# Transformer layer on eight cores: first norm's deviations one row further ahead, the gates cut into five parts, chunk loads moved into the output stage

## The edit

The deviation (`act_rstd1`) of tile i of the first norm is now issued on ScalarE one tile earlier in the row of copies. The gates leave `dve_lowrank` for `dve_gates`, the same operations in five parts, called between the units of the following tile; `pe_wxt` moves a little later. The first six chunk loads are issued inside the output stage, from other buffers, and GpSimd fetches the second bias behind chunk 6 and not before chunk 0. The buffer of a chunk now goes by its number in the sequence.

```diff
-A_CH = [(32 + 2 * i) * KB for i in range(6)]
+A_CH = [x * KB for x in (36, 38, 32, 34, 40, 42)]
+CH_TILE = [2, 3, 10, 11, 12, 13]
+CH_EARLY = {9: (0, 1), 14: (2, 3), 15: (4, 5)}
...
-    e.wait_ge(S.xtr[0], 16 * (s * 8 + 8))
-    e.dma_start(fv(m, A_FB[1], 512), d.fbb.ap()[1]).then_inc(S.fbl[1], 16)
...
             e.wait_ge(S.fbl[og % 2], 16 * (2 * s + og // 2 + 1))
-        e.wait_ge(S.cld[w % 6], 16 * (w // 6 + 1))
-        e.tensor_tensor(fv(m, A_CH[w % 6], 512), fv(m, A_CH[w % 6], 512), fv(m, A_FB[og % 2], 512),
+        k, n = chunk(s, v)
+        e.wait_ge(S.cld[k], 16 * (n + 1))
+        e.tensor_tensor(fv(m, A_CH[k], 512), fv(m, A_CH[k], 512), fv(m, A_FB[og % 2], 512),
                         ALU.add).then_inc(S.fbd, 1)
+        if v == 6:
+
+            e.wait_ge(S.xtr[0], 16 * (s * 8 + 8))
+            e.dma_start(fv(m, A_FB[1], 512), d.fbb.ap()[1]).then_inc(S.fbl[1], 16)
...
-            if x in (2, 4) or x % 2 == 0 and 8 <= x < 20:
-                act_rstd1(e, m, S, x // 2 + (1 if x < 8 else 0))
-            if x == 18:
-                act_rstd1(e, m, S, 10)
-                act_rstd1(e, m, S, 11)
+            if x in (2, 4) or x % 2 == 0 and 8 <= x <= 20:
+                act_rstd1(e, m, S, x // 2 + 1)
+            if x == 6:
+                act_rstd1(e, m, S, 4)
...
-    e.wait_ge(S.app2, s * NT + 14)
-    for v in range(64):
-        og, i = v // 16, v % 16
-        w = 64 * s + v
-        if og == 0:
-            e.wait_ge(S.x0st[i % 2], 16 * (s * 8 + max(7, i // 2 + 1)))
-            if i == 0:
-                e.wait_ge(S.x0st[1], 16 * (s * 8 + 7))
-        else:
-            n = 3 * i + og - 1
-            e.wait_ge(S.x2st[n % 8], 16 * (6 * s + n // 8 + 1))
-        if w >= 6:
-            e.wait_ge(S.ost[w % 6], 16 * (w // 6))
-        e.dma_start(fv(m, A_CH[w % 6], 512), d.x2.ap()[i][:, og * 512:(og + 1) * 512]).then_inc(S.cld[w % 6], 16)
+        if i in (9, 14, 15):
+
+            for v in CH_EARLY[i]:
+                e.wait_ge(S.app2, s * NT + CH_TILE[v] + 1)
+                e.wait_ge(S.x0st[CH_TILE[v] % 2], 16 * (s * 8 + CH_TILE[v] // 2 + 1))
+                act_chunk(e, d, m, S, s, v)
+    for v in range(6, 64):
+        act_chunk(e, d, m, S, s, v)
         if v == 8:
             act_gate(e, m, S, 4 * s + 3)
-        if v == 11:
+        if v == 13:
             act_wxt(e, m, S, s, 3)
+
+
+def act_chunk(e, d, m, S, s, v):
+
+    og, i = v // 16, v % 16
+    k, u = chunk(s, v)
+    if og == 0:
+        e.wait_ge(S.x0st[i % 2], 16 * (s * 8 + i // 2 + 1))
+    else:
+        n = 3 * i + og - 1
+        e.wait_ge(S.x2st[n % 8], 16 * (6 * s + n // 8 + 1))
+    if u:
+        e.wait_ge(S.ost[k], 16 * u)
+    e.dma_start(fv(m, A_CH[k], 512), d.x2.ap()[i][:, og * 512:(og + 1) * 512]).then_inc(S.cld[k], 16)
...
+            if og == 1 and i in (7, 11, 15):
+                yield from pe_wxt(e, m, S, s, (i - 7) // 4)
         if i >= 2:
             yield from pe_lowrank(e, m, S, s, i - 2)
-        if i in (6, 10, 14):
-            yield from pe_wxt(e, m, S, s, (i - 6) // 4)
     for og in range(4):
         e.wait_ge(S.wf[og % 2], 16 * (2 * s + og // 2 + 1))
         for i in range(NT):
             yield from pe_ffn(e, m, S, s, i, og)
             if og == 0 and i in (2, 3):
                 yield from pe_lowrank(e, m, S, s, 12 + i)
-            if og == 0 and i == 7:
+            if og == 0 and i == 8:
...
+            if og == 3:
+                ins.then_inc(S.n2st, 1)
+            elif i in (6, 10, 14):
+                dve_gates(e, m, S, 4 * s + (i - 6) // 4, og)
         e.wait_ge(S.n2st, 32 * s + 16 + i + 1)
         if r >= 2:
             e.wait_ge(S.app2, r - 1)
         e.bn_aggr(m.mv2[:, 2 * b:2 * b + 2], m.st2[:, 24 * i:24 * i + 24]).then_inc(S.n2ag, 1)
+        if i in (6, 10, 14):
+            dve_gates(e, m, S, 4 * s + (i - 6) // 4, 3)
+            dve_gates(e, m, S, 4 * s + (i - 6) // 4, 4)
         if i >= 2:
             dve_lowrank(e, m, S, s, i - 2)
+        if i in (5, 9, 13):
+            dve_gates(e, m, S, 4 * s + (i - 5) // 4, 0)
     for og in range(4):
         for i in range(NT):
             w = 64 * s + 16 * og + i
             u = unit_f(s, i, og)
-            ch = fv(m, A_CH[w % 6], 512)
+            ch = fv(m, A_CH[(16 * og + i) % 6], 512)
             e.wait_ge(S.fbd, w + 1)
             e.wait_ge(S.pj, u + 1)
             e.tensor_tensor(ch, m.pj[u % 2][:, :], ch, ALU.add).then_inc(S.pjev, 1)
             if og == 0 and i in (2, 3):
                 dve_lowrank(e, m, S, s, 12 + i)
+            if og == 0 and 3 <= i < 8:
+                dve_gates(e, m, S, 4 * s + 3, i - 3)
...
-    r, k = s * NT + i, i // 4
-    kk = 4 * s + k
-    o = 0
+    r = s * NT + i
     xa = lambda j, a, n: fv(m, A_XA, n, LAG * j + a)
     e.wait_ge(S.xam, r + 1)
-    e.tensor_copy(xa(i % 4, 0, LAG), m.tr[:, o:o + LAG]).then_inc(S.xaev, 1)
-    if i % 4 != 3:
-        return
+    if i % 4 == 0 and r:
+        e.wait_ge(S.wxa, r // 4)
+    e.tensor_copy(xa(i % 4, 0, LAG), m.tr[:, 0:LAG]).then_inc(S.xaev, 1)
+
+
+def dve_gates(e, m, S, kk, part):
+
     g = 19 * kk
+    xa = lambda j, a, n: fv(m, A_XA, n, LAG * j + a)
...
+    if part == 0:
+        e.wait_ge(S.xaev, 4 * kk + 4)
+        e.tensor_tensor(lg, strided(m.AF, A_XA // 4 + 128, [(LAG, 4), (1, 8)]),
+                        strided(m.gb, 0, [(0, 4), (1, 8)]), ALU.add).then_inc(S.gch, 1)
...
+    elif part == 1:
+        e.wait_ge(S.gch, g + 5)
...
+    elif part == 2:
+        e.wait_ge(S.gch, g + 10)
...
+        e.wait_ge(S.ge, kk + 1)
+        e.tensor_scalar(one(g2), one(ex), 1.0, None, ALU.add).then_inc(S.gch, 1)
...
+    elif part == 3:
+        e.wait_ge(S.gch, g + 15)
...
+    else:
+        e.wait_ge(S.gch, g + 19)
+        if kk:
+            e.wait_ge(S.wtp, kk)
+        for j in range(4):
...
```

More of the change, by code:

```diff
@@ L166, in halves_at, with chunk @@
     return sum(x <= pos for x in TENDS)
+def chunk(s, v):
+    return v % 6, s * len(range(v % 6, 64, 6)) + v // 6
 def units_at(s, pos):
@@ L300, in sp_program @@
     for i in range(6):
-        e.wait_ge(S.ost[i], 16 * len(range(i, 128, 6)))
+        e.wait_ge(S.ost[i], 32 * len(range(i, 64, 6)))
 def sp_vtr(e, m, S, s, t):
@@ L376, in sp_ffn @@
         og, i = v // 16, v % 16
-        w = 64 * s + v
+        k = v % 6
         e.wait_ge(S.pjev, unit_f(s, i, og) + 1)
-        e.dma_start(d.out.ap()[s][i][:, og * 512:(og + 1) * 512], fv(m, A_CH[w % 6], 512)).then_inc(S.ost[w % 6], 16)
+        e.dma_start(d.out.ap()[s][i][:, og * 512:(og + 1) * 512], fv(m, A_CH[k], 512)).then_inc(S.ost[k], 16)
         if v in (15, 31):
@@ L969, in dve_out @@
             ins = e.bn_stats(m.st2[:, 24 * i + 6 * og:24 * i + 6 * og + 6], row)
-        ins.then_inc(S.n2st, 1)
+            if og == 3:
+                ins.then_inc(S.n2st, 1)
+            elif i in (6, 10, 14):
+                dve_gates(e, m, S, 4 * s + (i - 6) // 4, og)
         e.wait_ge(S.n2st, 32 * s + 16 + i + 1)
@@ L1006, in dve_lowrank @@
     dl, ex, v1, v2, i1, i2, g1, g2 = 160, 164, 168, 172, 176, 180, 184, 188
[L1007 to L1050, removed]
@@ L1051, in dve_lowrank @@
-    ins.then_inc(S.wxa, 1)
+    if part == 0:
+        e.wait_ge(S.xaev, 4 * kk + 4)
+        e.tensor_tensor(lg, strided(m.AF, A_XA // 4 + 128, [(LAG, 4), (1, 8)]),
+                        strided(m.gb, 0, [(0, 4), (1, 8)]), ALU.add).then_inc(S.gch, 1)
+        e.wait_ge(S.gch, g + 1)
+        e.tensor_reduce(one(v1), lg, AX.X, ALU.max).then_inc(S.gch, 1)
+        e.wait_ge(S.gch, g + 2)
+        e.tensor_tensor(eq, lg, wide(v1), ALU.is_equal).then_inc(S.gch, 1)
+        e.wait_ge(S.gch, g + 3)
+        e.tensor_tensor(at, eq, iota, ALU.mult).then_inc(S.gch, 1)
+        e.wait_ge(S.gch, g + 4)
+        e.tensor_reduce(one(i1), at, AX.X, ALU.min).then_inc(S.gch, 1)
+    elif part == 1:
+        e.wait_ge(S.gch, g + 5)
+        e.tensor_tensor(m1, iota, wide(i1), ALU.is_equal).then_inc(S.gch, 1)
+        e.wait_ge(S.gch, g + 6)
+        e.scalar_tensor_tensor(lg, m1, NEG, lg, ALU.mult, ALU.add).then_inc(S.gch, 1)
+        e.wait_ge(S.gch, g + 7)
+        e.tensor_reduce(one(v2), lg, AX.X, ALU.max).then_inc(S.gch, 1)
+        e.wait_ge(S.gch, g + 8)
+        e.tensor_tensor(eq, lg, wide(v2), ALU.is_equal).then_inc(S.gch, 1)
+        e.tensor_tensor(one(dl), one(v2), one(v1), ALU.subtract).then_inc(S.gch, 1)
+    elif part == 2:
+        e.wait_ge(S.gch, g + 10)
+        e.tensor_tensor(at, eq, iota, ALU.mult).then_inc(S.gch, 1)
+        e.wait_ge(S.gch, g + 11)
+        e.tensor_reduce(one(i2), at, AX.X, ALU.min).then_inc(S.gch, 1)
+        e.wait_ge(S.gch, g + 12)
+        e.tensor_tensor(m2, iota, wide(i2), ALU.is_equal).then_inc(S.gch, 1)
+        e.wait_ge(S.ge, kk + 1)
+        e.tensor_scalar(one(g2), one(ex), 1.0, None, ALU.add).then_inc(S.gch, 1)
+        e.wait_ge(S.gch, g + 14)
+        e.reciprocal(one(g1), one(g2)).then_inc(S.gch, 1)
+    elif part == 3:
+        e.wait_ge(S.gch, g + 15)
```

(12 more changed lines are left out.)

## The computation

```python
def reference(x, Wq, Wk, Wv, Wo, W, b, lora_A, lora_B, gate_w, gate_b):
    # x: 16 sequences, 2048 rows, D = 2048; 16 heads of 128
    xn = layernorm(x)
    q, k, v = (heads(xn @ w.T) for w in (Wq, Wk, Wv))
    scores = clip(q @ k.T / sqrt(128), -1024, 1024) + alibi_slope * j + causal_mask
    x = x + (softmax(scores) @ v) @ Wo.T
    xn = layernorm(x)
    logits = xn @ gate_w.T + gate_b                  # 8 experts
    top2, idx = top_k(logits, 2); gates = softmax(top2)
    xA = einsum('nd,erd->ner', xn, lora_A)           # rank 16
    delta = sum of gates * (xA @ lora_B) over the two experts chosen
    return x + xn @ W.T + b + delta
```

## Baseline

| what | value |
|---|---|
| time, median of 3 (lowest to highest) | 2965.59 us (2812.07 to 3284.88) |
| profiled execution: its time, its span | 2815.02 us, 2813.4 us |
| spans of the eight cores | 2785.8 to 2813.4 us |
| TensorE busy | 2722.1 us, 97% of the span |
| VectorE, ScalarE, GpSimd busy | 1471.4, 880.4, 494.2 us |
| 28 to 78 us: TensorE busy, granted clock, queues busy | 34.24 of 50 us, 0.80, 77% |
| 0 to 28 us: queues busy | 92% |
| 940 to 1190 us: TensorE busy, queues busy | 243.31 of 250 us, 77% |
| load of a tile of x, issue to landing | 15.6 us (median) |

### Its profile

One profiled execution on the slowest core, in us unless ns is written; L12 is line 12 of the kernel. 1 busy time (PEld: TensorE's weight loads), 2 busy tenths in 40 slices (PEclk: granted clock), 3 DMA queues, 4 the chain that ended last, 5 costly groups with the idle time before them and its releaser, 6 DMA issues.

```text
span 2813.4 us, 50437 instructions; the slowest of 8 cores (2785.8 to 2813.4 us)
## 1 busy us (share of the span) xinstructions
PE 2722.1 (97%) x15972; PEld 1379.0 (49%) x15972; DVE 1471.4 (52%) x3096; ACT 880.4 (31%) x1929; POOL 494.2 (18%) x628
## 2 busy tenths in 40 slices
PE   5899999999999999999999999999999999999999
PEld 2455455555555544444445555555555554444444
DVE  4456666766766644421124556666666664444111
ACT  3555444444444300000005445444444441000000
POOL 3312111111100024333320000000000000444332
PEclk8999999999999999999999999999999999999999
DMA  8657978684431766989973324222322237668664
GB/s 269 91 106 131 137 109 132 113 126 87 79 61 20 211 202 175 195 175 214 184 156 58 55 46 65 42 42 42 65 41 44 46 98 228 176 170 195 177 173 132
DMA packets 352302, 342.44 MB, mean 122 GB/s; under 512 B 254896, under 2 KB 271408, under 8 KB 345904
## 3 DMA queue, kind: packets, MB, share of 16 engines
q1 hardware_dynamic: 284464, 168.21, 26.6%
q0 software_dynamic: 48064, 120.67, 22.7%
q10 hardware_dynamic: 19520, 50.34, 7.4%
HBM read 273.14 MB, written 92.27 MB: 130 GB/s over the span
## 4 chain that ended last, share of the span: by engine, by line
PE 88%; DMA 3%; DVE 3%; issue 2%; ACT 1%; POOL 1%; SPq 1%; DVEq 0%; ACTq 0%; POOLq 0%
PE pj L713 45%; PE pj L772 14%; PE pj L815 13%; PE sc L670 7%; PE z L690 5%; PE tr L690 2%; DMA arena<-x2d 1%; DMA r<-arena 1%; PE pj L820 1%; PE tr L789 1%; DMA arena<-arena 1%; POOL r L414 1%; ACT arena L570 1%; DMA out<-arena 0%; SPq L385 0%
## 5 line engine op out<-in xcount | busy, mean ns | idle before, releaser
L713 PE MATMUL pj<-r,arena 128*128 128x512 bf16 x6144 | 1517.3, 380 | 6.4 <-ACT r L530 6.4
L570 ACT ACTIVATE arena<-arena,cstt 128x512 bf16<-128x512 f32 (+3 forms) x1752 | 819.2, 510 | 1136.4 <-DVE arena L875 528.8
L713 PEld LDWEIGHTS pj<-r,arena 128*128 128x128 bf16 x6144 | 595.5, 98 | 557.6 <-issue 13.7
L815 PE MATMUL pj<-arena,r 128*128 128x512 bf16 x2048 | 467.6, 382 | 16.2 <-DVE arena L984 16.2
L878 DVE TENSOR_SCALAR arena<-sc 128x512 f32<-128x512 f32 (+3 forms) x640 | 407.0, 648 | 115.1 <-PE sc L670 107.1
L670 PE MATMUL sc<-arena 128*128 128x512 bf16 (+3 forms) x1152 | 385.0, 335 | 0.0
L875 DVE SCALAR_TENSOR_TENSOR arena<-sc,boundt 128x384 f32<-128x384 f32 (+3 forms) x512 | 246.8, 486 | 236.0 <-PE sc L670 201.7
L772 PE MATMUL pj<-r 128*128 128x512 bf16 x1536 | 338.7, 380 | 13.7 <-DVE r L967 13.7
L815 PEld LDWEIGHTS pj<-arena,r 128*128 128x128 bf16 x2048 | 200.6, 98 | 261.2 <-issue 25.8
L690 PE MATMUL z<-arena 128*128 128x129 bf16 x2453 | 310.6, 220 | 2.7 <-ACT arena L570 1.7
L690 PEld LDWEIGHTS z<-arena 128*128 128x128 bf16 x2453 | 207.0, 98 | 175.9 <-issue 10.1
(11 more groups left out here) (81 smaller groups left out, 1339.2 us busy)
## 6 DMA issues: line engine op xcount, KB each, us to landing
arena<-x2d ACTq DMA_DIRECT2D x128, 256.0 KB, 5.0
out<-arena SPq DMA_DIRECT2D x128, 256.0 KB, 4.2
r<-x POOLq DMA_DIRECT2D x96, 256.0 KB, 6.9
x2d<-r SPq DMA_DIRECT2D x96, 256.0 KB, 6.3
r<-x SPq DMA_DIRECT2D x16, 1024.0 KB, 15.6
arena<-wv POOLq DMA_DIRECT2D x32, 512.0 KB, 6.8
arena<-wk POOLq DMA_DIRECT2D x32, 512.0 KB, 9.6
arena<-wq POOLq DMA_DIRECT2D x32, 512.0 KB, 11.9
```

Of the source, the lines that this page charges most:

```text
L570: ins = e.activation(bv(m, A_PR[n % 6], w, u), fv(m, A_SP[n % 3], w, u), AF.Exp, bias=m.cst[:, bc:bc + 1])
L713: ins = e.matmul(m.pj[u % 2][:, :], bv(m, A_W[h % 2], 128, 2048 * k + c * DH), m.R1[:, c * SEQL + g * 512:c * SEQL + g * 512 + 512], start ...
L815: e.matmul(m.pj[u % 2][:, :], m.R2[:, c * SEQL + i * 128:c * SEQL + (i + 1) * 128], bv(m, A_WF[og % 2], 512, c * 512), start=(c == 0), sto ...
```

## On the chip

The kernel now needs 1.4% less time.

| | before | with the change |
|---|---|---|
| all executions, us | 2803.05, 2812.07, 2965.59, 3284.88 | 2765.32, 2766.57, 3165.33, 3290.84 |
| median of these, us | 2888.83 | 2965.95 |
| ratio to before | 1 | 0.986, 95% interval 0.9826 to 0.9893 |
| profiled execution, us | 2815.02 | 2766.57 |
| spans of the cores, us | 2785.8 to 2813.4 | 2749.9 to 2765.0 |

The median of 2965.95 us lies between two kinds of execution: in the two long ones of the change four or all eight cores were granted 0.82 to 0.91 of TensorE's clock, in the others 1.00, and the ratio is taken from executions of the second kind. Two further executions of the changed kernel, 2770.23 and 2770.45 us, are counted in the ratio but not in the median. The change makes the kernel 1.4% faster, some 39 us (a mean of 2768.1 us over four executions against 2807.6 us over two).

A forecast was written before the change was run, and what follows sets the result against it. TensorE, busy for 97% of the 2813.4 us span, was taken to bound the kernel; returned waits of 10 + 16 + 4 + 3 = 33 us take 2815 us to 2782 us, range 2758 to 2945 us.

The forecast's parts named there:

- the upper end of the range: Whole time: the upper part of 2758 to 2945 us was for the spread of the earlier times, 2812 to 3285 us, alone.
- Gates: Output stages and each sequence's last stage: cut in parts between units, nearly all TensorE waits for VectorE go, 16 us.
- The opening: Sequence 0, 28 to 110 us: deviations one row more ahead cut TensorE's waits by 10 us, not 23, queues being busy.
- Chunks: Start of the last stages: earlier chunk loads and later bias fetch save 2.7 us, and 1.2 us in sequence 1.
- Slower restarts after waits: Matmuls behind TensorE's waits: 16 took 5.24 us against 3.62 us; removing the waits gives back 3 us more.
- The other waits inside the first last stage: Around 1275 and 1295 us: they come from stores held up behind transposes on SyncE's queue, and stay.

## Afterwards

### Why the prediction was right about the change and wrong about the time

- **The time, 2782 us in a range of 2758 to 2945 us: wrong.** The median of the executions is 2965.95 us. The step that failed is the upper end of the range. It was to cover the spread that the kernel before had shown, but two of its three times at hand, 2966 and 3285 us, lay above it already. Of the four executions after the change two were long as well, and the median became the middle of 2766.57 and 3165.33 us. Where the median of so few falls is luck: with the two further executions, of 2770.23 and 2770.45 us, it would be 2770.3 us and inside the range. The size of the change was forecast as 33 us less, which is within 2%; measured are a ratio of 0.986, some 39 us less, and 2766.57 us in the profiled execution.
- **The main cause of the measured outcome** is time that TensorE, busy for 97% of the span, lost to others and got back in two places. The first norm's rows are ready earlier, which shortened the stretch up to the last transpose from 107.4 to 94.9 us in the median of the cores, about half of it in waits and half in a higher granted clock. VectorE no longer works through the gates at one go, which is most of the 7.5 and 7.4 us by which the two output stages got shorter. On one chip the kernel before took 2798.40 us at best, with the new order of deviations alone 2783.84 us and with the whole change 2764.88 us. On another, where the kernel before took 2833.89 us and the whole change did not run, the change with the gates called at one go took 2818.23 us, with the old order of deviations 2814.62 us, and without its chunk part 2788.98 us. So the order and the gates carry the gain.
- **Gates: 16 us forecast, and right in mechanism.** The forecast was that nearly all of TensorE's waits for VectorE behind the gates go once the gates stand in parts between the units. The chain was put at some 10 us; in the kernel that calls the five parts at one go it is 7.0 us long (1062.80 to 1069.79 us). The waits count, not its length: in the output stages each was 1.8 to 2.7 us. The two output stages got 7.5 and 7.4 us shorter, and with the gates called at one go the first of them was 7.2 us longer again on the core that had no other wait there (9.0 us in the median), and the second last stage 4.0 us. Cutting up the work of VectorE without removing any of it paid, because VectorE now empties a bank between two parts, before TensorE has to stop.
- **The opening: 10 us forecast, all of it as waits; 12.5 us measured in the median of the cores, of which the waits are only half.** In whole times it is 14.6 us between the best times of the kernel before and of the one with the new order alone, and 16 us by their ratio of 0.9943 (7 to 25 us by its interval). The prediction put the clock at nothing here, and so came near the size in part by luck. Up to its last transpose TensorE does the same work before and after. In the medians of the cores its idle time there fell from 44.7 to 38.4 us, 6.3 us, and its busy time from 63.3 to 56.4 us, 6.9 us, as the same instructions ran at a higher clock (each median is taken by itself, so the two do not add up to 12.5 us). The slowest core before, then the slowest after, from the start to the last transpose: length, busy time of TensorE, its weight loads, VectorE, ScalarE and GpSimd, granted clock, share of the queues, GB/s:

```profile
0.00:106.60 106.60, 64.05 (x424) 36.24 (x425) 53.73 (x104) 45.46 (x98) 44.23 (x48) 0.90 0.72 198
```

```profile
0.00:97.30 97.30, 57.80 (x425) 33.40 (x425) 53.75 (x104) 45.49 (x99) 44.08 (x48) 0.98 0.82 215
```

  With the order put back the median idle and busy times are 44.9 and 62.9 us again, and with the order alone they are 36.8 and 56.6 us. The argument for 10 us and not 23 us of waits was that the row loads fill the queues. These are busier than before (0.77 to 0.90 from 28 to 95 us, against 0.71 to 0.74). What the prediction did not name is the new wait: ScalarE's order now has tile 4's deviation ahead of tile 3's last two copies, and that tile's load lands late: VectorE waits 10.56 us for it. In the timeline of ScalarE and of VectorE, core 1 after:

```profile
34.79 0.20 ACT L547 ACTIVATE rs<-mv 128x1 f32<-128x1 f32 x1 [9.58 <-DVE mv L861]
...
35.19 1.01 ACT L540 ACTIVATE r<-z 128x1024 bf16<-128x1024 bf16 x1
36.10 1.02 ACT L540 ACTIVATE r<-sc 128x1024 bf16<-128x1024 bf16 x1
...
31.85 2.47 DVE L857 BATCH_NORM_STATS2 st<-r 128x6 f32<-128x512 f32 x4 [10.56 <-DMA r<-x]
```

  The transposes that the copies at 35.19 and 36.10 us take up had ended by 26.71 us, and the first projection waits for the copies until 37.36 us. The Trainium skill, "PSUM — Partial Sum Buffer", section "Engine vs sequencer instructions", says that the queues of ScalarE, VectorE and GpSimd are strictly first in, first out; the trace agrees, with two finished halves of a tile standing 9.6 us behind a one-column operation. About half of the wait is no loss: with tile 4's deviation issued later the first projection started 6.1 us earlier, and the last transpose 2.8 us.
- **Chunks: 4 us forecast (2.7 us and 1.2 us)**, as the first six chunks are fetched before the last stage begins. The wait of TensorE at the start of the first last stage fell from 3.38 us to 0.37 us and returned (0.98 to 4.48 us over the cores) when the chunk loads were put back; that stage then took 241.9 us against 237.6 us. So the mechanism holds; in the time of the whole kernel it could not be resolved.
- **Slower restarts after waits: 3 us forecast, and about right as a mean.** The 16 matmuls behind the wait at the start of the first last stage went from 5.24 us to 3.61 us. From 900 us on TensorE has 83 waits of over 0.9 us in the kernel before, all eight cores together, and behind 18 of them the next 16 matmuls took 4.9 to 6.3 us. At some 1.7 us each that is an estimate of 3.8 us a core, and the slow restarts are spread from none to five on a core; after the change three are left on all eight.
- **The other waits inside the first last stage, put down to held-up stores and forecast to stay: wrong as put.** They had been read on one core, the slowest. That core spent 254.4 us in the stage, the median core 242.4 us. In the change's first profile no core has a wait above 1.0 us inside it, while a second profile of the same kernel has waits of 2.6 to 3.4 us on three cores. So they differ from execution to execution, and no run ties them to the change; what causes them was not tested. They make up most of the step from 37 us less on the median core to 48.4 us less on the slowest: that much of the gain of the slowest core is luck.

### What to carry to other kernels

Where an engine that empties accumulator banks also has a long chain of tiny operations, put the chain in parts between the evictions; each part has to be shorter than the time in which the banks fill. Where the granted clock is low among the waits, taking them away can bring back more than their own length, so compare the busy time of the same work too. When an operation is moved ahead in an in-order queue, ask what input it waits for and what ready work it now stands in front of. Before a wait is counted, or called fixed, look at it on every core, and give a range for the reported median the full spread of the times at hand.

### What the runs showed of the hardware that had not been expected

- A wait of 2.17 us was followed by 16 matmuls of 128x512 in 5.30 us instead of 3.62 us, at a granted clock of 0.66 on average over that stretch. From 1076.60 us on the clock was back at 1.00. The two later waits of 2.23 us in the same stage were followed by 3.61 us, so not every such wait brings the slower level; in the kernel before a wait of 3.29 us did not bring it either (core 3, at 1200.6 us). The stretches of the kernel with the gates whole, core 1: length, busy time of TensorE, its weight loads, VectorE, ScalarE and GpSimd, granted clock, share of the queues, GB/s:

```profile
1070.54:1075.50 4.96, 4.96 (x16) 1.93 (x17) 1.93 (x3) 0.00 (x0) 0.00 (x0) 0.66 0.89 280
1072.00:1075.00 3.00, 3.00 (x9) 1.06 (x7) 0.57 (x1) 0.00 (x0) 0.00 (x0) 0.50 0.93 307
1076.60:1080.00 3.40, 3.40 (x20) 1.59 (x17) 1.29 (x4) 0.41 (x2) 1.13 (x3) 1.00 0.21 80
```

- With the rows ready earlier the clock of the opening was higher: from 28 to 95 us the granted clock was 0.85 to 0.92 before and 0.97 to 1.00 after, over the eight cores, and 0.82 to 0.92 with only the order of the deviations put back. The same columns, the slowest core before and then the slowest after:

```profile
28.00:95.00 67.00, 46.99 (x284) 24.35 (x285) 36.14 (x70) 25.75 (x55) 24.71 (x23) 0.85 0.72 201
```

```profile
28.00:95.00 67.00, 48.04 (x341) 25.54 (x342) 41.95 (x82) 34.67 (x77) 30.02 (x28) 0.97 0.80 211
```

  TensorE ran 341 matmuls and transposes in 48.04 busy us, against 284 in 46.99 us. The share of 0.66 above is a mean over a stretch that held two levels, full speed and the 0.50 of its middle row. The Trainium skill, "TensorE: Matmul & The Clock Gate", section "What's actually happening", gives two states of the clock, 1.2 and 2.4 GHz; the trace agrees on this core. On cores 4 to 7 of the same execution a share between can also be the level itself: core 4 was granted 0.81 from 947 to 972 us, with TensorE busy throughout.
